# Pair 1's second query half in the idle context bank, its parts taken in the first steps, and all pairs written out on TensorE and ScalarE

**Profiler page.** One profiled execution on the slowest core, in us unless ns is written; L12 is line 12 of the kernel. 1 busy time (PEld: TensorE's weight loads), 2 busy tenths in 40 slices (PEclk: granted clock), 3 DMA queues, 4 the chain that ended last, 5 costly groups with the idle time before them and its releaser, 6 DMA issues.

```text
span 240.8 us, 6921 instructions
## 1 busy us (share of the span) xinstructions
PE 226.4 (94%) x2440; PEld 162.5 (67%) x2460; DVE 196.5 (82%) x591; ACT 155.1 (64%) x309; POOL 116.4 (48%) x179
## 2 busy tenths in 40 slices
PE   8799999999599999999999999999989999999995
PEld 2555469946377676776775867767767888865474
DVE  3988799987669989989899898998999637368793
ACT  2667873855378778787887788878878500344660
POOL 8342776692124676647746676468472400300320
PEclk9999999999889999999999999999999999999999
DMA  6999974011121418338264173432724140000005
GB/s 227 273 384 313 184 140 90 4 44 43 35 55 48 87 32 115 80 80 98 44 131 87 34 121 65 93 88 50 124 46 90 32 58 0 3 0 1 3 1 174
DMA packets 51587, 21.53 MB, mean 89 GB/s; under 512 B 42268, under 2 KB 51304, under 8 KB 51304
## 3 DMA queue, kind: packets, MB, share of 16 engines
q1 hardware_dynamic: 50360, 20.01, 38.1%
q10 hardware_dynamic: 1200, 1.18, 1.4%
HBM read 7.55 MB, written 1.05 MB: 36 GB/s over the span
## 4 chain that ended last, share of the span: by engine, by line
PE 38%; DVE 32%; issue 12%; ACT 10%; POOL 4%; DMA 1%; ACTq 1%; DVEq 0%; POOLq 0%
PE bank L1067 12%; DVE bank L901 11%; PE bank L1360 8%; DVE pT_lo L908 6%; ACT prob L643 4%; PE bank L1175 3%; ACT pT_hi L649 3%; DVE nmax L901 3%; PE bank L1258 2%; DVE craw L916 2%; PE bank L1266 2%; POOL wo_lo L466 2%; PE bank L1285 2%; DMA X<-in_L_attn_x_dram 1%; PE bank L1229 1%
## 5 line engine op out<-in xcount | busy, mean ns | idle before, releaser
L643 ACT ACTIVATE prob<-bank,nmax 128x384 f32<-128x384 f32 (+3 forms) x120 | 57.1, 517 | 24.5 <-DVE nmax L901 24.4
L901 DVE CUSTOM_DVE_ANT_0 bank<-bank,maskneg 128x384 f32<-128x384 f32 (+3 forms) x128 | 60.6, 506 | 1.9 <-PE bank L1258 1.9
L908 DVE TENSOR_TENSOR pT_lo<-bank,pT_hi 128x512 f16<-128x512 f32 x72 | 49.1, 681 | 9.9 <-ACT pT_hi L649 9.9
L649 ACT CAST pT_hi<-bank 128x512 f16<-128x512 f32 x72 | 42.9, 595 | 5.2 <-PE bank L1266 5.0
L1266 PE MATMUL bank<-ident,prob 128*128 128x128 f32 x288 | 45.9, 282 | 0.1
L1285 PEld LDWEIGHTS bank<-lat,pT_hi 128*128 128x128 f16 x288 | 26.8, 96 | 21.9 <-DVE pT_lo L908 16.5
L1285 PE MATMUL bank<-lat,pT_hi 128*128 128x65 bf16 x288 | 34.4, 194 | 3.8 <-DVE pT_lo L908 3.1
L478 POOL TENSOR_TENSOR cst<-craw,rsum 128x256 f32<-128x256 f32 x30 | 18.4, 612 | 38.2 <-DVE rsum L921 38.2
L1258 PE MATMUL bank<-latT_lo,wqo 128*128 128x384 bf16 (+3 forms) x128 | 34.4, 302 | 0.9
L1286 PE MATMUL bank<-lat,pT_hi 128*128 128x64 bf16 x288 | 34.3, 196 | 0.0
L1287 PE MATMUL bank<-lat,pT_lo 128*128 128x65 bf16 x288 | 34.0, 193 | 0.0
(11 more groups left out here) (192 smaller groups left out, 502.3 us busy)
## 6 DMA issues: line engine op xcount, KB each, us to landing
wqo<-stage SPq DMA_DIRECT2D x64, 64.0 KB, 2.0
wqo<-in_L_attn_W_o_dram SPq DMA_DIRECT2D x2, 1024.0 KB, 6.5
wqo<-in_L_attn_W_q_dram SPq DMA_DIRECT2D x1, 2048.0 KB, 13.1
out_dram<-X SPq DMA_DIRECT2D x8, 128.0 KB, 1.8
X<-in_L_attn_x_dram ACTq DMA_DIRECT2D x1, 512.0 KB, 6.4
cT<-in_L_attn_W_uk_dram SPq DMA_DIRECT2D x1, 512.0 KB, 15.1
cT<-in_L_attn_W_uv_dram SPq DMA_DIRECT2D x1, 512.0 KB, 10.2
cT<-in_L_ffn_w_dram SPq DMA_DIRECT2D x1, 384.0 KB, 4.6
```

Of the source, the lines that this page charges most:

```text
L643: last = nc.scalar.activation(far_prob[:, cols] if u == AFAR else prob[:, u % 2, cols], score_bank(r, j)[:, cols], ACT.Exp, bias=nmax[:, u ...
L649: nc.scalar.copy(pT_hi[:, j % 2, :], bank[3 + j % 2][:, :]).then_inc(pThi_ready, 1)
L901: last = nc.vector.tensor_tensor_reduce(out=src[:, at:at + P * (q + 1)], in0=src[:, at:at + P * (q + 1)], in1=maskneg[:, SEQ - P * (q + 1) ...
L908: nc.vector.tensor_tensor(pT_lo[:, j % 2, :], bank[3 + j % 2][:, :], pT_hi[:, j % 2, :], ALU.subtract).then_inc(pTlo_ready, 1)
```

**Timings so far.**

| | us |
|---|---|
| median of 3 runs | 241.26 (241.16 to 242.54) |
| the profiled execution's own time | 242.55 |
| its span in the trace | 240.8 |
| TensorE busy in the span | 226.4 (94%) |
| VectorE busy | 196.5 (82%) |
| ScalarE busy | 155.1 (64%) |
| GpSimd busy | 116.4 (48%) |

**Reference program.**

```python
x = x + 0.5 * ffn(layernorm(x))        # mixture of 12 small experts, top 2
x = x + attn(layernorm(x))             # the part that the change touches
x = x + 0.5 * ffn(layernorm(x))

def attn(x):                           # x: (2, 512, 256), 16 heads of 128, latent 64
    latents = x @ W_down.T
    keys, values = latents @ W_uk.T, latents @ W_uv.T
    q = x @ W_q.T                      # split into heads, likewise keys and values
    scores = where(causal, q k^T / sqrt(128), -inf)
    return (softmax(scores) @ v) @ W_o.T
```

**Modification.** For pair 1 the second query half is written to bank 6 instead of bank 7, and TensorE makes all six of its terms before step 0. ScalarE and VectorE split pair 1's first half within step 0 instead of before it, and ScalarE takes the second half in step 1, not 2. Waits are added where bank 6 and `stage` are used again. The hardware loop over three pairs at a time on TensorE and ScalarE becomes straight code.

```diff
-    FIRST_QUERY_BANK = [4, 0]
+    FIRST_QUERY_BANK = {(0, 0): 4, (0, 1): 0, (1, 1): 6}
+        def query_bank(i, t):
+            return bank[FIRST_QUERY_BANK.get((i, t), QUERY_BANK)]
...
 # GpSimd, split_second_queries
                 pool.wait_ge(u_taken, i)
+                pool.wait_ge(u_lo, i * 2 + 1)
...
 # ScalarE
-            def attention_step(i, r, j):
+            def attention_step(i, j):
                 if not beyond(i, j + 3):
-                    exponent(i, r, j + 3)
+                    exponent(i, j + 3)
                 if j == 7 and not beyond(i + 2, 0):
                     split_queries(i + 2, 0)
-                if j == 2 and not beyond(i + 1, 0):
+                if i == 0 and j == 0:
+                    split_queries(1, 0)
+                if j == (2 if i else 1) and not beyond(i + 1, 0):
                     take_queries(i + 1)
...
-            exponent(0, 0, 2)
-            split_queries(1, 0)
-            attention_step(0, 0, 0)
-            with act.Fori(0, NP // TURN) as turn:
-                for r in range(TURN):
-                    for j in range(1, UNITS + 1):
-                        attention_step(turn * TURN + r, r, j)
-            for i in range(NP // TURN * TURN, NP - 1):
+            exponent(0, 2)
+            attention_step(0, 0)
+            for i in range(NP - 1):
                 for j in range(1, UNITS + 1):
-                    attention_step(i, i, j)
+                    attention_step(i, j)
...
 # VectorE
                 if not beyond(i, j + 4):
                     row_max(i, j + 4)
+                if i == 0 and j == 0:
+                    split_queries(1, 0)
...
             row_max(0, 3)
-            split_queries(1, 0)
             attention_step(0, 0)
...
 # TensorE, piece_of_queries
-                if beyond(i + ahead, 0):
+                if beyond(i + ahead, 0) or (i + ahead, t) == (1, 1):
                     return
                 if first == 0 and t == 0:
                     pe.wait_ge(u_taken, i + 1)
+                    pe.wait_ge(u_lo, (i + 1) * 2 + 1)
 # context
+                if i == 0 and j == 2:
+                    pe.wait_ge(u_taken, 1)
 # the start of the attention
             pe.wait_ge(lat_ready, 1)
+            queries(1, 1)
             pe.wait_ge(m_lo, 4)
-            pe.wait_ge(u_lo, 3)
-            queries(1, 1, 0, 4)
-            attention_step(0, 0, 0)
-            with pe.Fori(0, NP // TURN) as turn:
-                for r in range(TURN):
-                    for j in range(1, UNITS + 1):
-                        attention_step(turn * TURN + r, r, j)
-            for i in range(NP // TURN * TURN, NP - 1):
+            attention_step(0, 0)
+            for i in range(NP - 1):
                 for j in range(1, UNITS + 1):
-                    attention_step(i, i, j)
+                    attention_step(i, j)
```

More of the change, by code:

```diff
@@ L312, in turned, with score_bank @@
             return sum(k % UNITS != AFAR for k in range(j + 1))
-        def score_bank(r, j):
-            return bank[(r + j) % TURN]
+        def score_bank(i, j):
+            return bank[(i * UNITS + j) % TURN]
+        def query_bank(i, t):
+            return bank[FIRST_QUERY_BANK.get((i, t), QUERY_BANK)]
         def beyond(i, j):
-            return isinstance(i, int) and i * UNITS + j >= NP * UNITS
+            return i * UNITS + j >= NP * UNITS
         @block.sync
@@ L623, in take_queries, with exponent @@
                 act.wait_ge(u_ps, i * 2 + 2)
-                nc.scalar.copy(u_raw[:, :], bank[QUERY_BANK][:, :]).then_inc(u_taken, 1)
+                nc.scalar.copy(u_raw[:, :], query_bank(i, 1)[:, :]).then_inc(u_taken, 1)
             def split_queries(i, t):
-                if not (isinstance(i, int) and i == 0):
+                if i > 0:
                     act.wait_ge(u_moved[t], i * 64)
-                if not (isinstance(i, int) and i < 2):
+                if i > 1:
                     act.wait_ge(u_lo, i * 2)
                 act.wait_ge(u_ps, i * 2 + (t + 1))
-                nc.scalar.copy(stage[:, 0, tokens(t)], bank[FIRST_QUERY_BANK[t] if isinstance(i, int) and i == 0 else QUERY_BANK][:, :]).then_inc(u_hi, 1)
-            def exponent(i, r, j):
+                nc.scalar.copy(stage[:, 0, tokens(t)], query_bank(i, t)[:, :]).then_inc(u_hi, 1)
+            def exponent(i, j):
                 u = j % UNITS
@@ L642, in exponent @@
                     cols = slice(at, at + P * (q + 1))
-                    last = nc.scalar.activation(far_prob[:, cols] if u == AFAR else prob[:, u % 2, cols], score_bank(r, j)[:, cols], ACT.Exp,
+                    last = nc.scalar.activation(far_prob[:, cols] if u == AFAR else prob[:, u % 2, cols], score_bank(i, j)[:, cols], ACT.Exp,
                                                 bias=nmax[:, u, n:n + 1], scale=-1.0)
@@ L675, in _ @@
             split_fold(2)
-            exponent(0, 0, 0)
-            exponent(0, 0, 1)
+            exponent(0, 0)
+            exponent(0, 1)
             split_fold(3)
             split(0, 0)
-            exponent(0, 0, 2)
-            split_queries(1, 0)
-            attention_step(0, 0, 0)
-            with act.Fori(0, NP // TURN) as turn:
-                for r in range(TURN):
-                    for j in range(1, UNITS + 1):
-                        attention_step(turn * TURN + r, r, j)
-            for i in range(NP // TURN * TURN, NP - 1):
+            exponent(0, 2)
+            attention_step(0, 0)
+            for i in range(NP - 1):
                 for j in range(1, UNITS + 1):
-                    attention_step(i, i, j)
+                    attention_step(i, j)
             for j in range(1, UNITS - 2):
-                attention_step(NP - 1, NP - 1, j)
+                attention_step(NP - 1, j)
             def split_last_context(b):
@@ L889, in split_queries @@
                 dve.wait_ge(u_hi, i * 2 + (t + 1))
-                nc.vector.tensor_tensor(stage[:, 1, tokens(t)], bank[FIRST_QUERY_BANK[t] if isinstance(i, int) and i == 0 else QUERY_BANK][:, :], stage[:, 0, tokens(t)],
+                nc.vector.tensor_tensor(stage[:, 1, tokens(t)], query_bank(i, t)[:, :], stage[:, 0, tokens(t)],
                                         ALU.subtract).then_inc(u_lo, 1)
@@ L1224, in queries @@
             def queries(i, t, first=0, until=len(QUERY_TERMS)):
-                dst = bank[FIRST_QUERY_BANK[t] if isinstance(i, int) and i == 0 else QUERY_BANK]
+                dst = query_bank(i, t)
                 for n in range(first, until):
@@ L1243, in piece_of_queries, with scores @@
                 queries(i + ahead, t, first, until)
-            def scores(i, r, j):
+            def scores(i, j):
                 u = j % UNITS
@@ L1249, in scores @@
                     pe.wait_ge(u_moved[first_use[u]], i * 64 + 64 * (j // UNITS + 1))
-                if not (isinstance(i, int) and i == 0 and j < TURN):
+                if not (i == 0 and j < TURN):
                     pe.wait_ge(prob_ready, i * UNITS + (j - TURN + 1))
-                dst = score_bank(r, j)
+                dst = score_bank(i, j)
                 for n, (b, q, at) in enumerate(HEAD_UNITS[u % HU]):
@@ L1262, in transposes @@
                 pe.wait_ge(prob_ready, i * UNITS + (j + 1))
-                if not (isinstance(i, int) and i == 0 and j < 2):
+                if not (i == 0 and j < 2):
                     pe.wait_ge(pTlo_ready, i * TURNED + turned(j - 2))
@@ L1289, in context, with attention_step @@
                     last.then_inc(ctx_ps, 1)
-            def attention_step(i, r, j):
+            def attention_step(i, j):
                 if not beyond(i, j + 4):
-                    scores(i, r, j + 4)
+                    scores(i, j + 4)
                 if j in QUERY_PIECES:
@@ L1332, in _ @@
             for j in range(2):
-                scores(0, 0, j)
+                scores(0, j)
             pe.wait_ge(n_lo, 3)
@@ L1338, in _ @@
             transposes(0, 0)
-            scores(0, 0, 2)
+            scores(0, 2)
             pe.wait_ge(m_lo, 3)
-            scores(0, 0, 3)
+            scores(0, 3)
             pe.wait_ge(lat_ready, 1)
+            queries(1, 1)
             pe.wait_ge(m_lo, 4)
-            pe.wait_ge(u_lo, 3)
-            queries(1, 1, 0, 4)
-            attention_step(0, 0, 0)
-            with pe.Fori(0, NP // TURN) as turn:
-                for r in range(TURN):
-                    for j in range(1, UNITS + 1):
-                        attention_step(turn * TURN + r, r, j)
-            for i in range(NP // TURN * TURN, NP - 1):
+            attention_step(0, 0)
+            for i in range(NP - 1):
                 for j in range(1, UNITS + 1):
-                    attention_step(i, i, j)
+                    attention_step(i, j)
             TERMS = [(0, 0), (0, 1), (1, 0)]
```

**After the run.**

| | before | after |
|---|---|---|
| median time, us | 241.21 (241.15 to 242.54, 4 runs) | 244.57 (244.43 to 245.3, 4 runs) |
| profiled execution: time, span, mean granted clock | 242.55, 240.8, 0.993 | 244.43, 241.7, 0.993 |
| TensorE idle before the first work that was moved | 2.95 | none |
| TensorE idle before the far context | none | 2.60 |
| start of the far context of pair 0 | 70.33 | 69.54 |

The "far context" is the context of unit 1, the unit whose probabilities a DMA transposes. All rows but the first are those of one traced execution of each kernel.

A forecast was written before the change was run, and what follows sets the result against it. Nothing is saturated in pair 0's first steps; from about 70 us TensorE is busy some 97%, so a remaining shift should reach the end. Terms: -0.9 - 0.3 + 0.9 = -0.3 us, giving 241.0 us, range 238.8 to 242.7.

The forecast's parts named there:

- the transpose would go out at 66.45: Pair 0's far probabilities: SyncE issues their transpose at 66.45 us again, it lands at 69.45, and TensorE waits 2.5 us.
- a low-clock stretch: Behind TensorE's new idle time in pair 0: a second stretch at low clock, costing 0 to 1.3 us, mostly near 0.9.
- a long fourth move: SyncE's moves take 3.7 us, not 2.4; transpose lands at 70.75; with 1.3 us of low clock, 243.0 us.
- 0.9 us as saved: Far context of pair 0: start before, 70.33, less transpose landing at 69.45; at most 0.9 us of 2.5 to 3 survives.
- writing out the pairs changes nothing: Loops of TensorE and ScalarE made straight code: no visible effect, as the last pair, already written out, keeps the looped rhythm.
- further 0.3 us for engines that had run ahead: First steps of pair 0: perhaps 0.3 us more saved because VectorE and ScalarE have run ahead.

**Why the prediction was wrong.**

**The main cause.** The change takes away one idle stretch of TensorE (2.95 us) and runs into another a few microseconds on: the DMA transpose of pair 0's "far" probabilities, which the far context (the context of pair 0's unit 1) needs. SyncE issues that transpose behind the moves of pair 1's first query half, and the change itself made those moves 1.2 us later (63.90 us instead of 62.71), by splitting that half after step 0's exponential instead of before it. The transpose lets TensorE go on at 69.54 us, after 2.60 us of idle time. Behind this wait comes a stretch of low clock: 0.60 on average over 70 to 74 us in the trace, and a mean granted clock of 0.993 or less in every one of ten executions. With the transpose issued first, the changed kernel's span fell from 241.7 to 237.5 us and its time from 244.6 to 239.9. With only the split put back before the exponential the wait fell to 1.59 us, the low stretch was gone and the time fell to 241.0 us, although bank 6 and the early start were still there; its spans, 238.9 to 239.2 us, lie a little under the 239.4 to 240.2 us of the kernel before at a full clock. So within this change it is the later split that turns a small gain into a loss.

**What was right.** The prediction said that the transpose would go out at 66.45, land at 69.45, and hold TensorE from about 67.0 for 2.5 us. Measured: 66.40, 69.54, 66.9 and 2.60 us. It said that a low-clock stretch could follow, and one did. As the way to end slower it named a long fourth move; that did not recur (2.38 us for four moves), and wasn't needed for a loss.

**The step that failed.** The prediction took the far context's start in the kernel before, 70.33 us, subtracted the expected landing of 69.45, and counted 0.9 us as saved. The 70.33 came from an execution that had a low-clock stretch of its own, at 242.55 us, while the time to be predicted from was 241.26 us, which belongs by its size to the executions without one. With the wait in the kernel before filled by matmuls that nobody reads, its clock stays at 1.00 and the far context starts at 68.66 us. So the term was not 0.9 us saved but 0.9 us lost (69.54 - 68.66). In spans: 240.3 us for the changed kernel with its own wait filled in that way, 239.5 for the kernel before at a full clock. The prediction also took the transpose's earlier issue, 66.45 us, from that same execution, whose four moves took 3.62 us, and so saw no delay there. Where they took 2.38 us the unchanged order sent the transpose out at 65.25, so the change delays it by about 1.15 us (66.40 - 65.25). Those long moves did not make the far context late: with only the loops written out it started at 70.09 at a low clock, behind a transpose that had gone out at 65.26.

**The term that was mis-sized.** The low clock was entered as 0 to 1.3 us, mostly 0.9. It costs 1.5 us (241.8 us of span, the median of the seven executions with one low stretch, against 240.3 with the wait filled), it came every time, and in three of ten executions there was more of it (mean clock 0.985, span 242.6 to 242.8; the one that was traced had it about twice as long). The kernel before escapes it in 17 of 40 executions, with spans of 239.4 to 240.2 us; three of the four it was compared with first, at 241.15 to 241.26 us, fit that group by their times. Behind a wait of 1.59 us it did not come in four executions. The page "TensorE: Matmul & The Clock Gate" of the Trainium skill, section "What's actually happening", names the two levels, 1.2 and 2.4 GHz, and says that what lowers the clock is TensorE's own inactivity. By that rule filling the wait should keep the clock. The trace agrees: 1.00 with 11 added matmuls, 0.60 without.

**What was left out.** That writing out the pairs changes nothing holds for the span: with that alone the kernel had the same two groups, near 239.4 and near 240.9 us. It doesn't hold for the time. Kernels with the loop stood 1.68 to 1.81 us above their span in all 48 executions; kernels with written out pairs mostly 1.73 to 1.99, but 2.16 to 2.95 in 10 of 40. With the loops written out and nothing else it was 3 of 10, against none of 21 beside it. The share is uneven: none of ten with the wait filled, three of the first four of the changed kernel (2.70 to 2.75 us), which is 1.0 us of the 3.4. That such executions come with straight code is shown; what the extra time consists of is open, since it lies outside the trace. The page "Runtime: NRT & Kernel Launch" of the Trainium skill, section "Instruction fetch mechanics", says that a taken branch stalls when its target is not among the code already fetched, and gives this as one reason to unroll. No such stall shows here: removing the loop shortened no span.

**The sum, after the fact,** for the first comparison: 0.8 us for the later transpose (240.3 - 239.5), 1.5 us of low clock (241.8 - 240.3), 1.0 us outside the span (2.73 - 1.75), together 3.3 of the measured 3.4 us. The prediction's further 0.3 us for engines that had run ahead is not seen: the transposes of the next two steps start 0.76 and 2.47 us after the far context with the wait filled, 0.74 and 2.44 us in the kernel before with its own wait filled.

**What to carry to other kernels.**

Before a row of a profile is subtracted from, look whether the profiled execution is of the same kind as those that gave the median: here it was 1.3 us slower and had a low-clock stretch just ahead of the row used. When an engine is started earlier, follow everything that it will next wait for, and look above all at what the change itself moves later; a transfer that is issued in a fixed order behind others is the first to ask about. If the engine's early start ends in a wait elsewhere, a cheap remedy can be to reorder the issue of that one transfer: here it turned 1% slower into 0.8% faster (ratio 0.9918, 0.9878 to 0.9958).

**What the runs showed of the hardware.**

- The low stretch followed idle stretches of TensorE of different lengths, not always. In the kernel with a 2.60 us idle stretch (66.9 to 69.5 us, with 0.94 us of idle time shortly before) it came in ten of ten executions. In the one with 2.95 us (60.6 to 63.6 us) it came in 23 of 40, and in the one with 1.59 us in none of four. It also came in one of six where the longest traced idle stretch there was 0.94 us. The lengths are from one or two traces of each kernel. The length alone doesn't decide it. Filling the stretch with matmuls that nobody reads kept the clock at 0.999 or more in 17 of 17 executions.
- When the clock falls differs between executions. In one of the changed kernel work resumed at 69.54 us at full speed (four transposes in 0.63 us at 70.29), and four transposes at 73.08 took 1.10 us. In another the first matmul after the same wait, at 69.77, already took 0.23 us instead of 0.20, and four transposes at 71.07 took 1.10 us.
- The time of an execution and the span of its trace can differ by an amount that depends on the program: 1.68 to 1.81 us with a loop, up to 2.95 us with the same work written out.
